# A two-layer decoder kernel: the PEER stage written out without a loop, and the mixture-of-experts stage rearranged

## What was changed

PEER: all 32 tiles are written out on every engine; the score product of each 128 query rows with a 128x256 block matrix becomes two products of 64 rows each with a 128-column half of a smaller matrix. The residual is stored to the output tile by tile during the fifth stage, and only its last four tiles in the last one. Mixture of experts: four buffers of normalised tokens in place of two, the second weight matrices loaded after all stores of tokens, 16 sorting steps for four pairs each in place of 64, 71 tiles in place of 72, the gather of tile j+4 issued in front of the scatter of tile j, and the gates copied out of the gathered rows by ScalarE, so that a gather waits for that copy in place of two other engines.

```diff
 # PEER
-        keys = sb("keys", [P, 4 * KEYS])
+        keys = sb("keys", [P, 2 * KEYS])
         def run(eng, first, macro, rest):
             first()
-            macro(0, 0)
-            macro(1, 1)
-            with eng.Fori(1, TILES // 2 - 1) as i:
-                macro(2 * i, 0)
-                macro(2 * i + 1, 1)
-            macro(TILES - 2, 0)
-            macro(TILES - 1, 1)
+            for t in range(TILES):
+                macro(t, t % 2)
             rest()
                 for k in range(4):
-                    mm = nc.tensor.matmul(ps_s[:, k // 2, (k % 2) * 256:(k % 2 + 1) * 256], qT[:, k, :], keys[:],
-                                          start=True, stop=True)
+                    for half in range(2):
+                        rows = slice(64 * half, 64 * (half + 1))
+                        mm = nc.tensor.matmul(ps_s[:, half, k * 2 * KEYS:(k + 1) * 2 * KEYS], qT[rows, k, :], keys[rows, :],
+                                              start=True, stop=True)
 # fifth stage, SyncE
+            def store(z, n, b):
+                sp.wait_ge(z.z_used, n + 1)
+                sp.wait_ge(loaded, 16 * NLOAD)
+                tiles = bass.ds(b * TT, TT)
+                sp.dma_start(rows[:, tiles, :], x_all[:, tiles, :]).then_inc(x_out, 16)
-            each(sp, [fetch])
+            for z in streams:
+                fetch(z, 0, z.k)
+            with sp.Fori(1, B // NS) as n:
+                for z in streams:
+                    fetch(z, n, NS * n + z.k)
+                for z in streams:
+                    store(z, n - 1, NS * (n - 1) + z.k)
+            sp.wait_ge(x_out, 16 * (B - NS))
 # mixture of experts
 JT = (TOKENS * TOPE + E * (P - 1)) // P
-JT += JT % 2
-        xn = sb("xn", [P, 2, GT, D])
+        xn = sb("xn", [P, XN, GT, D])            # XN = 4
             for g in range(G):
                 group = slice(g * GT, (g + 1) * GT)
                 sp.wait_ge(xn_ready, g + 1)
-                sp.dma_start(rows[:, group, 0:D], xn[:, g % 2]).then_inc(xn_out[g % 2], 16)
+                sp.dma_start(rows[:, group, 0:D], xn[:, g % XN]).then_inc(xn_out[g % XN], 16)
+            tail = slice(TILES - NS * TT, TILES)
+            sp.dma_start(tiles_of(out[0:TOKENS, :])[:, tail, :], x_all[:, tail, :]).then_inc(x_out, 16)
+            for g in range(G):
                 sp.dma_start(w2[:, g:g + 1], w2_in[:, g:g + 1]).then_inc(weights, 16)
             sp.wait_ge(rw_ready, 1)
             sp.dma_start(rows[:, :, D:ROW], rw[:]).then_inc(rw_out, 16)
-            sp.dma_start(tiles_of(out[0:TOKENS, :]), x_all[:]).then_inc(x_out, 16)
-                    nc.scalar.activation(xgT[:, par].rearrange("p c q -> p (c q)"), ps_x[:, 0:D], ACT.Copy).then_inc(xgt_used, 1)
+                    wait(act, gate_ready, 2 * i + par - 1)
+                    nc.scalar.activation(xgT[:, par].rearrange("p c q -> p (c q)"), ps_x[:, 0:D], ACT.Copy)
+                    nc.scalar.activation(gates[:, par, :], xg[:, par, D:ROW], ACT.Copy).then_inc(xgt_used, 1)
             def gather(j):
-                wait(pool, xgt_done, j - 1)
-                wait(pool, gate_ready, j - 1)
+                wait(pool, xgt_used, j - 1)
...
-            for j in range(3):
+            for j in range(4):
                 gather(j)
             pool.wait_ge(x_out, 16)
             for j in range(JT):
-                if j + 3 < JT:
-                    gather(j + 3)
+                if j + 4 < JT:
+                    gather(j + 4)
                 scatter(j)
-                wait(dve, xn_out[g % 2], 16 * (g // 2))
+                wait(dve, xn_out[g % XN], 16 * (g // XN))
-            for t in range(TILES):
-                for k in range(TOPE):
-                    n = TOPE * t + k
-                    wait(dve, hot_used, n + 1 - HOTS)
-                    nc.vector.tensor_scalar(rowhot[:, n % HOTS, :], iota16[:], rowf[:, t, k:k + 1], None, ALU.is_equal)
-                    nc.vector.tensor_scalar(tilehot[:, n % HOTS, 0, :], iota16[:, 0:JT], tilef[:, t, k:k + 1], float(t + 1),
-                                            ALU.is_equal, ALU.mult)
-                    nc.vector.tensor_scalar(tilehot[:, n % HOTS, 1, :], iota16[:, 0:JT], tilef[:, t, k:k + 1], pid[:],
-                                            ALU.is_equal, ALU.mult).then_inc(hot_ready, 1)
+            for n in range(NHOT):                 # NHOT = 16, HOTS = 4
+                wait(dve, hot_used, n - 1)
+                few = slice(n * HOTS // TOPE, (n + 1) * HOTS // TOPE)
+                nc.vector.tensor_tensor(rowhot[:, n % 2], iota16[:].unsqueeze(1).broadcast_to((P, HOTS, P)),
+                                        rowb[:, few, :].rearrange("p t k -> p (t k)").unsqueeze(2).broadcast_to((P, HOTS, P)),
+                                        ALU.is_equal)
+                for h in range(HOTS):
+                    t, k = divmod(HOTS * n + h, TOPE)
+                    ins = nc.vector.scalar_tensor_tensor(tilehot[:, n % 2, h], iota16[:, 0:JT].unsqueeze(1).broadcast_to((P, 2, JT)),
+                                                         tilef[:, t, k:k + 1],
+                                                         names[:, t, :].unsqueeze(2).broadcast_to((P, 2, JT)),
+                                                         ALU.is_equal, ALU.mult)
+                ins.then_inc(hot_ready, 1)
-                    dve.wait_ge(gathered[par], 16 * (i + 1))
+                    dve.wait_ge(xgt_used, 2 * i + par + 1)
-                    nc.vector.tensor_copy(gate[:, par:par + 1], xg[:, par, D:ROW][:, bass.ds(ex, 1)]).then_inc(gate_ready, 1)
+                    nc.vector.tensor_copy(gate[:, par:par + 1], gates[:, par, bass.ds(ex, 1)]).then_inc(gate_ready, 1)
```

More of the change, by code:

```diff
@@ L1348, in _ @@
             run(dve, first, macro, rest)
+NS = 2
+TOKENS = B * S
 def bidaf_stage(nc, stats, ident, d):
@@ L1357, in bidaf_stage @@
         stats.open(r)
-        NS = 2
         wl = r.sb("wl", [P, 4 * DC, D])
@@ L1368, in bidaf_stage @@
         step = r.sem("step")
-        astep = r.sem("astep")
+        x_out = r.sem("x_out")
         class Stream:
@@ L1447, in _ @@
             sp.dma_start(b3[:], d["bidaf_b"]).then_inc(loaded, 16)
+            rows = d["out"][0:TOKENS, :].rearrange("(t p) c -> p t c", p=P)
+            def store(z, n, b):
[3 more added lines that the diff above has]
+                sp.dma_start(rows[:, tiles, :], x_all[:, tiles, :]).then_inc(x_out, 16)
             def fetch(z, n, b):
@@ L1677 @@
 GT = 4
-TOKENS = B * S
+XN = 4
 ROW = D + E
 JT = (TOKENS * TOPE + E * (P - 1)) // P
-JT += JT % 2
 MAXT = TOKENS // P
@@ L1725, in moe_stage @@
         tilef = sb("tilef", [P, TILES, TOPE])
-        rowf = sb("rowf", [P, TILES, TOPE])
         total = sb("total", [P, E])
@@ L1738, in moe_stage @@
         HOTS = 4
-        rowhot = sb("rowhot", [P, HOTS, P], BF16)
-        tilehot = sb("tilehot", [P, HOTS, 2, JT], BF16)
+        NHOT = TOPE * TILES // HOTS
+        rowhot = sb("rowhot", [P, 2, HOTS, P], BF16)
+        tilehot = sb("tilehot", [P, 2, HOTS, 2, JT], BF16)
+        names = sb("names", [P, TILES, 2], BF16)
+        rowb = sb("rowb", [P, TILES, TOPE], BF16)
         placed = sb("placed", [P, 2, JT])
@@ L1747, in moe_stage @@
         xgT = sb("xgT", [P, 2, DC, P])
+        gates = sb("gates", [P, 2, E])
         gate = sb("gate", [P, 2])
@@ L1766, in moe_stage @@
         xn_ready = sem("xn_ready")
-        xn_out = [sem(f"xn_out{p}") for p in range(2)]
+        xn_out = [sem(f"xn_out{p}") for p in range(XN)]
         rw_out = sem("rw_out")
@@ L1823, in all_tiles @@
                 tile_step(e, i, 1)
-            tile_step(e, JT // 2 - 1, 0, forward=(True, False))
-            tile_step(e, JT // 2 - 1, 1, forward=(False, False))
-            e.result(JT // 2 - 1, 1)
+            tile_step(e, JT // 2 - 1, 0)
+            tile_step(e, JT // 2 - 1, 1, forward=(True, False))
+            tile_step(e, JT // 2, 0, forward=(False, False))
+            e.result(JT // 2, 0)
         class Part:
@@ L1886, in turn_x @@
                     for t in range(GT):
-                        mm = nc.tensor.transpose(ps_t[:, g % 2, c, t * P:(t + 1) * P], xn[:, g % 2, t, c * P:(c + 1) * P],
+                        mm = nc.tensor.transpose(ps_t[:, g % 2, c, t * P:(t + 1) * P], xn[:, g % XN, t, c * P:(c + 1) * P],
                                                  ident[:])
@@ L1915, in _ @@
             mm.then_inc(rank_done, 1)
-            last = TOPE * TILES - 1
-            for n in range(TOPE * TILES):
+            for n in range(NHOT):
                 pe.wait_ge(hot_ready, n + 1)
-                nc.tensor.matmul(ps_y[:, 0, 0:2 * JT], rowhot[:, n % HOTS, :],
-                                 tilehot[:, n % HOTS, :, :].rearrange("p a j -> p (a j)"),
-                                 start=(n == 0), stop=(n == last)).then_inc(hot_used, 1)
+                for h in range(HOTS):
+                    mm = nc.tensor.matmul(ps_y[:, 0, 0:2 * JT], rowhot[:, n % 2, h, :],
```

(41 more changed lines are left out.)

## The computation

```python
x = x + causal_attention(layernorm(x))
x = x + cross_attention(layernorm(x), ctx)
x = x + peer(layernorm(x))
x = x + band_attention(layernorm(x))
x = x + bidaf(layernorm(x), ctx)
x = x + moe(layernorm(x))

def peer(x):                       # 8 heads, 64 + 64 keys, 10 best
    q1, q2 = split((x @ Wq + bq).reshape(B, S, 8, 64))
    v1, i1 = top_k(einsum('bshd,nd->bshn', q1, K1), 10)
    v2, i2 = top_k(einsum('bshd,nd->bshn', q2, K2), 10)
    vals, best = top_k(all_sums(v1, v2), 10)
    expert_idx = take(all_pairs(i1 * 64 + i2), best)
    h = gelu(einsum('bsd,bshkd->bshk', x, W_down[expert_idx])) * softmax(vals)
    return einsum('bshk,bshkd->bsd', h, W_up[expert_idx])

def moe(x):                        # 8 experts, 2 per token, hidden 1024
    routed = softmax(x @ Wr + br), only the 2 best kept, normalised to 1
    h = relu(einsum('bsd,edh->ebsh', x, W1) + b1)
    return einsum('bse,ebsd->bsd', routed, einsum('ebsh,ehd->ebsd', h, W2) + b2)
```

## Baseline

| what | value |
|---|---|
| time, median of three runs | 4071.61 us (4066.42 to 4080.31) |
| time of the profiled execution | 4071.27 us |
| its span | 4069.5 us |
| TensorE, VectorE, ScalarE, GpSimd busy | 84%, 73%, 27%, 41% |
| VectorE busy in 1400 to 1600 us (four tiles of PEER) | 188.89 of 200 us |
| TensorE busy in the same stretch | 181.26 of 200 us |
| sorting steps (rowhot, tilehot), by the chain | 3452.54 to 3485.86 us |
| expert tiles, by the chain | 3496.90 to 4055.13 us |
| TensorE busy in 3500 to 3700 us (expert tiles) | 190.33 of 200 us |

### Its profile

One profiled execution on the slowest core, in us unless ns is written; L12 is line 12 of the kernel. 1 busy time (PEld: TensorE's weight loads), 2 busy tenths in 40 slices (PEclk: granted clock), 3 DMA queues, 4 the chain that ended last, 5 costly groups with the idle time before them and its releaser, 6 DMA issues. The chain is left out here.

```text
span 4069.5 us, 98588 instructions
## 1 busy us (share of the span) xinstructions
PE 3425.7 (84%) x33488; PEld 2849.1 (70%) x33489; DVE 2980.0 (73%) x11747; ACT 1109.9 (27%) x2400; POOL 1658.6 (41%) x1626
## 2 busy tenths in 40 slices
PE   6999858784899988889999999777786886799998
PEld 4777635444788888888888888555554666688887
DVE  6778646667999999999999999499995444433332
ACT  1333424442222222222222222154442111122221
POOL 3223122212666666666666667532320000233332
PEclk8999968876999999999999999899997886799999
DMA  5344344432000000000000000244441005466665
GB/s 148 100 113 106 82 112 111 112 83 93 2 2 3 2 2 2 2 2 2 2 2 2 2 2 2 65 107 104 107 105 32 7 7 173 131 168 168 169 171 130
DMA packets 256580, 278.71 MB, mean 68 GB/s; under 512 B 43841, under 2 KB 200641, under 8 KB 255713
## 3 DMA queue, kind: packets, MB, share of 16 engines
q1 hardware_dynamic: 242401, 254.81, 22.1%
q0 software_dynamic: 13824, 19.18, 3.1%
HBM read 188.88 MB, written 72.42 MB: 64 GB/s over the span
## 5 line engine op out<-in xcount | busy, mean ns | idle before, releaser
L1129 POOL TENSOR_TENSOR peer_hot_v<-peer_hot_e,peer_parts 80x512 bf16<-80x512 bf16 x768 | 1038.1, 1378 | 505.0 <-DVE peer_hot_e L1168 504.1
L974 PE MATMUL peer_ps_u<-peer_up,peer_g 128*128 128x256 f32 x2048 | 547.9, 416 | 0.6 <-DVE x_all L1285 0.6
L955 PEld LDWEIGHTS peer_ps_h<-peer_xnT,peer_down 128*128 128x128 f32 x4096 | 511.6, 197 | 15.6
L955 PE MATMUL peer_ps_h<-peer_xnT,peer_down 128*128 128x128 f32 x4096 | 510.1, 279 | 0.0
L965 PE MATMUL peer_ps_w<-peer_hot_v,peer_hot_u 80*128 80x32 bf16 x12288 | 347.7, 177 | 177.1 <-DVE peer_g L1180 94.1
L965 PEld LDWEIGHTS peer_ps_w<-peer_hot_v,peer_hot_u 80*128 80x128 bf16 x12288 | 335.3, 97 | 204.0 <-DVE peer_hot_u L1172 109.4
L974 PEld LDWEIGHTS peer_ps_u<-peer_up,peer_g 128*128 128x128 f32 x2048 | 407.8, 208 | 55.6 <-issue 1.0
L1052 ACT ACTIVATE peer_g<-peer_ps_h 128x512 f32<-128x512 f32 x256 | 152.9, 597 | 901.9 <-PE peer_ps_h L955 901.9
L1172 DVE TENSOR_TENSOR peer_hot_u<-peer_count,peer_uvT 80x2048 bf16<-80x2048 bf16 x256 | 344.8, 1347 | 0.0
L1940 PE MATMUL moe_ps_t<-moe_xgT,moe_w 128*128 128x128 f32 x2304 | 275.3, 278 | 0.0
L1998 POOL DMA_INDIRECT moe_xg<-moe_xn_rows,moe_source x72 | 71.5, 993 | 485.7 <-DVE moe_target L2099 451.2
(11 more groups left out here) (353 smaller groups left out, 6874.2 us busy)
## 6 DMA issues: line engine op xcount, KB each, us to landing
moe_w<-in_moe_w SPq DMA_DIRECT2D x144, 512.0 KB, 4.9
causal_qs<-causal_qscratch SPq DMA_DIRECT2D x32, 384.0 KB, 3.8
cross_qs<-cross_qscratch SPq DMA_DIRECT2D x32, 384.0 KB, 3.6
band_qs<-band_qscratch SPq DMA_DIRECT2D x32, 384.0 KB, 3.9
moe_w<-in_moe_w SPq DMA_DIRECT2D x8, 1024.0 KB, 9.5
causal_qscratch<-causal_part SPq DMA_DIRECT2D x32, 192.0 KB, 2.0
causal_kscratch<-causal_part SPq DMA_DIRECT2D x32, 192.0 KB, 2.0
causal_ks<-causal_kscratch SPq DMA_DIRECT2D x32, 192.0 KB, 4.3
```

The costliest lines, as they stand in the source:

```text
L955: mm = nc.tensor.matmul(ps_h[:, n % 2, k * P:(k + 1) * P], down[:, c, 4 * n + k, :], xnT[:, par, c, :], start=(c == 0), stop=(c == DC - 1))
L974: mm = nc.tensor.matmul(ps_u[:], g[:, par, v, :], up[:, v, :], start=(v == 0), stop=(v == EV - 1))
L1129: ins = nc.gpsimd.tensor_tensor(hot_v[0:SEL, n % RING, part], hot_e[0:SEL, n % RING], w, ALU.mult)
```

## Forecast, written ahead of the run

The prediction took VectorE to bound PEER and TensorE the expert tiles, mostly behind late gathers. Its terms, 33 + 30 + 7 + 5 = 75 us less, gave 3997 us, between 3970 and 4022.

## On the chip

Faster: a run takes 2.5% less time than it did.

The changed kernel took 3973.1 us (median of four runs, 3967.9 to 3977.37) beside 4074.14 us before: a ratio of 0.9752, with a 95% interval of 0.9731 to 0.9774, so 92 to 110 us less. A second measurement gave 0.9782 (0.9765 to 0.9798). The forecast was 75 us less.

The account below looks back on a forecast made before the run.

Parts of the forecast that it names:

- its two main terms: PEER's loop jumps, 33 us, and the expert tiles' gather wait, 30 us with the dropped tile included.
- The other way out: PEER written out: each of 28 tiles pays two fetch stalls of 2.56 us, 143 us, giving 4140 us; slower 0.03.
- VectorE bounds PEER, and the loop's jumps are its loss: PEER: VectorE sets the pace; writing the loop out removes thirteen gaps of 2.56 us, 33 us.
- Halved score products are worth nothing: PEER: they take 2 us per tile from TensorE, which has idle time there, so nothing was counted.
- The gather lands last in the expert tiles: Expert tiles: in most pairs products wait for the gather; issuing it one tile earlier saves 30 us, dropped tile included.
- the tile without a wait: Expert tiles: four tiles without a gather wait took 29.74 us, 7.44 each; 71 such tiles make 528 us.
- Sorting 7 us: Sorting before the expert tiles: 64 steps take 33 us of VectorE; fewer, wider operations take 26, 7 less.
- Normalising 5 us: Normalising waits 16.3 us for its stores, of which only the first 4.7 us held TensorE: 5 us less.
- Nothing elsewhere: Up to PEER, band attention, fifth stage: 0 us; the earlier output store and later weight loads lie off the path.

## Looking back

### Why the gain came, and why it was larger than forecast

The forecast was 3997 us; 3973 were measured. Two causes, both named ahead, make nearly all of the gain: the jumps of PEER's loop (41 us in the trace, by putting the loop back) and the gather of the expert tiles (46 us in the trace with the dropped tile). The sizes of most terms were off, both large ones too low and the one for normalising too high, so that the sum erred a little less than its two main terms did together. The other way out, that straight code would stall for its own instructions in every tile, did not come: written out, VectorE waited for issue nowhere between 1200 and 2400 us.

**VectorE bounds PEER, and the loop's jumps are its loss: right, sized too low.** The forecast counted the idle time ahead of the first add behind each jump, thirteen gaps of 2.56 us, 33 us. With the loop of two tiles put back alone, the adds that open PEER's steps spanned 40.6 us more; with a loop of four tiles, which has 6 jumps in place of 13, 20.7. A jump costs 2.6 to 2.7 us, and every tile in a loop another 0.17. In the kernel before, a step with a jump took 51.9 us on the mean, 3.1 more than written out. There TensorE stood still as well, 26.6 us in 23 waits for issue from 1200 to 2400 us, and VectorE waited up to 1.0 us more for the scores. The step that failed is the size of this term: it took one idle gap for the price of the jump and left out what the delays behind the jump and the tiles of the loop pay. The whole stage gained 44.9 us in the trace: 41.4 for the loop, and 3.5 between the kernel before and the changed one with its loop put back.

The mechanism is in the trace as far as idle time without a releaser goes ("issue"), and in the bytes of the instruction queue: the larger of the two loaded 3.64 MB with the loop of two tiles, 3.41 with four and 3.16 written out. The Trainium skill, page "Runtime: NRT & Kernel Launch", section "Instruction fetch mechanics", says that instructions are fetched ahead in sequence, and that a taken branch to a target outside the pages held makes the engine wait for a fetch. The trace agrees with that rule: most of the price is one of the jump (2.6 to 2.7 us) and not of the tile (0.17 us), and the loop of the expert tiles, with about 100 products of TensorE per iteration in the trace where PEER's has about 1200, shows every tile at 7.25 us, the jump included. The three instruction loads are the larger queue's; that the jump's wait is such a fetch is the page's rule, and no run here measured the fetch by itself.

**Halved score products are worth nothing: right for nearly every step, short by about 5 us for the stage.** The forecast put TensorE's saving at 2 us per tile; 0.8 was measured, as 2.0 us is what all the old score products of a tile took. With the old products in the changed kernel, PEER's steps stay at 48.8 us but for two or three; beside the changed kernel on one chip the total was 0.1% higher by the ratios (0.9793 and 0.9782 of the time before, inside the intervals) and 10 us by the medians. But the whole stage took 1653.4 and 1653.9 us with the old products and 1647.9 to 1648.8 with the halved ones in three executions. The step that failed took TensorE's idle time to make its work free in the whole stage: that held where VectorE sets the step, but not at the start, where the first result came about 2 us later, nor in the few steps where VectorE waited 1.0 us for the scores. A busy share of 91% does not make an engine the bound where another one sets the step.

**The gather lands last in the expert tiles: right, sized too low.** A tile of the expert stage now takes 7.25 us, and no chain names a gather. With the gather put back to three tiles ahead, and all else as changed, the wait came back (7.59 us per tile, 26 us in all). The reason is a ring across an in-order queue: the gather stands behind a scatter that needs a finished result, and that ring is 15.45 us long for two tiles where TensorE needs 14.5. One tile more ahead stretches it over three tiles. The step that failed is the tile without a wait: 7.44 us were read from four tiles in which the chain named no gather, but in three of them TensorE's first products or transposes took longer (3.72, 3.72 and 3.65 us where an undisturbed tile takes 3.57; up to 0.43 where it takes 0.22). Such a tile pays even when the chain names only TensorE. So 0.5 us per tile came back and not 0.3, beside the dropped tile. Of the 38.7 us that 71 tiles gained so, 12 did not go away with the fourth tile ahead, and no run settles where they come from.

**Sorting 7 us, measured 5.9: right, by the traces alone.** Sixteen steps of 1.71 us took the place of 64 of 0.52, 27.5 us for 33.3; it was not put back by itself.

**Normalising 5 us, measured under 1: wrong.** The forecast took a wait of 4.7 us of VectorE for a wait of TensorE. TensorE stood only 1.8 us there before. From its first transposes to the end of the router it took 37.9 us before and 37.3 after. In both it had stood idle for 12 us, and its granted clock was low in most of the stretch (0.59 before and 0.55 after, on the mean). From 10 us (before) and 7.5 us (after) behind its first transposes to the end it was 0.50, the lower of its two levels (2.4 and 1.2 GHz), and one group of transposes and logits then took 5.0 us. At that pace TensorE sets the time, and VectorE's waits for its stores did not.

**Nothing elsewhere: wrong by some microseconds.** The fifth stage took 7.2 us more in the profiled execution. It is not the store that was moved there: with that store and PEER's loop put back, it took 270.1 us, beside 271.2 before. Over the eight profiled executions it follows the granted clock, from 270 us at 0.86 to 288 us at 0.78, with the same work. So some 17 us of a difference between two single executions here can be what the clock did in them. The stretches up to PEER and of the band attention, with no edit, differed by 5.6 us less and 2.7 us more; the cause of that is open.

### What to carry to other kernels

Where a loop's body is long, price a jump by the length of the steps with a jump against those without, not by the one idle gap that the waits name; a second loop length (here 13 jumps and 6) shows whether the price is one of the jump or of the body. Where a transfer stands in an in-order queue behind one that needs a result, add up the whole ring from result to result and divide by the tiles that it spans: if that is above the time of a tile without waits (15.45 us for two tiles here, beside 14.5), the transfer sets the pace, and one tile more ahead can take it out. Take the time of a tile without waits from tiles whose parts all have their shortest times: four that merely named no transfer gave 7.44 us here, where 7.25 was right. An engine's wait counts only where the engine that sets the pace waits with it.

### What was not expected of the hardware

A jump in PEER's loop stopped VectorE for 2.4 to 2.9 us, while the jump in the short loop of the expert tiles left every tile at 7.25 us. TensorE's first products behind a wait took 3.72 us in place of 3.57, and the transposes ahead of them 0.43 in place of 0.22, so that a wait costs more than its idle time: TensorE's idle time for gathers was 24.0 us before, in 35 waits, and the tiles gained 38.7 us beside the dropped one. And the fifth stage, unchanged in its arithmetic, spread from 270 to 288 us with granted clocks of 0.86 to 0.78.
